# Final state turned by DMA, layer norm one layer earlier, state kept scaled, low part on GpSimd

## The edit

1. The final state, like the states between, is split into two float16 parts, turned by DMA into `fin_hi` and `fin_lo`, and added by four VectorE operations to `x_out`, which is now loaded from `x` by DMA, not copied by ScalarE. TensorE turns only the last graph's final state.
2. The state `hT` is kept times 2^11 (`H_SCALE`).
3. The low part is subtracted by GpSimd, not by VectorE.
4. The layer norm of the next pair moves to items 2 and 3; its low part and the mask stay in items 4 and 5, at their head. In the first item, `ln_scale(1)` of VectorE and `ln_hi(1)` of ScalarE go further back.

```diff
+            def turn_fin(p, m):
+
+                for j in range(DC):
+                    sp.wait_ge(h_hi_ready, halves(p, ITEMS - 2 + m, j))
+                    sp.dma_start_transpose(fin_hi[m][:, j, :, :], hT_hi[m][1][:, j, :]).then_inc(fin_turned[m], 16)
+                    sp.wait_ge(h_lo_ready, halves(p, ITEMS - 2 + m, j))
+                    sp.dma_start_transpose(fin_lo[m][:, j, :, :], hT_lo[m][1][:, j, :]).then_inc(fin_turned[m], 16)
+
+            def load_xo(p, m, first):
+
+                if not first:
+                    sp.wait_ge(stored[m], loads(p - 1))
+                sp.dma_start(x_out[m][:, :, :], graph(x, p, m)).then_inc(xo_loaded[m], 16)
...
+            def update_lo(p, q, j):
+                l, m = q // 2, q % 2
+                pool.wait_ge(h_hi_ready, halves(p, q, j))
+                pool.tensor_tensor(hT_lo[m][(l + 1) % 2][:, j, :], hT[m][:, j, :], hT_hi[m][(l + 1) % 2][:, j, :],
+                                   ALU.subtract).then_inc(h_lo_ready, 1)
+
+            def item(p, q, last):
+                if q < ITEMS - 1 or not last:
+                    update_lo(p, q, 0)
+                if q // 2 == 1 and not last:
+                    rstd(p + 1, q % 2)
+                if q < ITEMS - 1 or not last:
+                    update_lo(p, q, 1)
...
             def item(p, q, first, last):
                 m = q % 2
...
+                if q >= ITEMS - 2 and not last:
+                    act.wait_ge(ln_centered, graphs(p + 1, m))
+                    ln_hi(m)
+                gates(p, q, 0, first, last)
                 if first and q == 0:
                     act.wait_ge(ln_centered, 2)
                     ln_hi(1)
-                if 2 <= q < 4:
-                    copy_x(p, m, first)
-                gates(p, q, 0)
                 if first and q + 1 < LAYERS:
 
                     split_layer(q + 1)
-                gates(p, q, 1)
-                if q >= ITEMS - 2 and not last:
-                    act.wait_ge(ln_centered, graphs(p + 1, m))
-                    ln_hi(m)
+                gates(p, q, 1, first, last)
...
             def add_out(p, m):
 
+                dve.wait_ge(xo_loaded[m], loads(p))
+                dve.wait_ge(fin_turned[m], fin_turns(p))
+                for fin, done in ((fin_hi[m], out_hi_added), (fin_lo[m], out_added)):
+                    if fin is fin_lo[m]:
+                        dve.wait_ge(out_hi_added, DC * graphs(p, m))
+                    for d in range(DC):
+                        part = x_out[m][:, :, d * P:(d + 1) * P]
+                        dve.scalar_tensor_tensor(out=part, in0=fin[:, d, :, :], scalar=1.0 / H_SCALE, in1=part,
+                                                 op0=ALU.mult, op1=ALU.add).then_inc(done, 1)
...
-            def update_lo(p, q, j):
-                l, m = q // 2, q % 2
-                dve.wait_ge(h_hi_ready, splits(p, q, j))
-                dve.scalar_tensor_tensor(out=hT_lo[m][(l + 1) % 2][:, j, :], in0=hT[m][:, j, :], scalar=H_SCALE,
-                                         in1=hT_hi[m][(l + 1) % 2][:, j, :], op0=ALU.mult,
-                                         op1=ALU.subtract).then_inc(h_lo_ready, 1)
...
             def item(p, q, first, last):
                 l, m = q // 2, q % 2
-                ahead = q >= ITEMS - 2 and not last
+                ahead = l == 1 and not last
...
                 if first and q == 0:
+                    dve.wait_ge(ln_rstd_ready, 2)
+                    ln_scale(1)
                     dve.wait_ge(ln_rs_ready, 2)
                     ln_center(1)
...
+                if l == LAYERS - 1 and not last:
+                    dve.wait_ge(adj_loaded[m], loads(p + 1))
+                    make_mask(m)
+                    dve.wait_ge(ln_hi_ready, graphs(p + 1, m))
+                    ln_lo(m)
...
-                if q < 2 and not first:
-
-                    if m == 1:
-                        pe.wait_ge(out_added, 2 * graphs(p - 1, 0))
-                    pe.wait_ge(h_new, halves(p - 1, ITEMS - 2 + m, DC - 1))
-                    turn_out(m)
-
                 if l == 0:
                     pe.wait_ge(mask_ready, graphs(p, m))
...
-            pe.wait_ge(h_new, halves(PAIRS - 1, ITEMS - 2, DC - 1))
-            turn_out(0)
             pe.wait_ge(h_new, halves(PAIRS - 1, ITEMS - 1, DC - 1))
-            pe.wait_ge(out_added, 2 * graphs(PAIRS - 1, 0))
             turn_out(1)
```

More of the change, by code:

```diff
@@ L51, in gnn_kernel @@
     ITEMS = 2 * LAYERS
-    SPLITS = ITEMS - 2
     WCOLS = GATES // 2
@@ L102, in gnn_kernel @@
         x_out = [sb(f"x_out{m}", [P, SC, D], F32) for m in range(2)]
+        fin_hi = [sb(f"fin_hi{m}", [P, DC, SC, P], F16) for m in range(2)]
+        fin_lo = [sb(f"fin_lo{m}", [P, DC, SC, P], F16) for m in range(2)]
         nat_hi = [sb(f"nat_hi{m}", [P, DC, SC, P], F16) for m in range(2)]
@@ L165, in gnn_kernel @@
         stored = [sem(f"stored{m}") for m in range(2)]
-        x_copied = sem("x_copied")
+        xo_loaded = [sem(f"xo_loaded{m}") for m in range(2)]
         mask_ready = sem("mask_ready")
@@ L178, in gnn_kernel @@
         out_turned = sem("out_turned")
+        out_hi_added = sem("out_hi_added")
         out_added = sem("out_added")
         turned = [sem(f"turned{m}") for m in range(2)]
+        fin_turned = [sem(f"fin_turned{m}") for m in range(2)]
         agg_ready = sem("agg_ready")
@@ L212, in halves, with fin_turns @@
             return DC * ITEMS * p + (DC * q + j + 1)
-        def splits(p, q, j):
-            return DC * SPLITS * p + (DC * q + j + 1)
+        def fin_turns(p):
+            return 16 * 2 * DC * (p + 1)
         def turns(p, l):
@@ L241, in load_x @@
             def load_x(p, m):
+                if p > 0:
+                    sp.wait_ge(ln_centered, graphs(p - 1, m))
                 sp.dma_start(x_in[m][:, :, :], graph(x, p, m)).then_inc(x_loaded[m], 16)
@@ L262, in turn_h @@
                 for j in range(DC):
-                    sp.wait_ge(h_hi_ready, splits(p, q, j))
+                    sp.wait_ge(h_hi_ready, halves(p, q, j))
                     sp.dma_start_transpose(nat_hi[m][:, j, :, :],
                                            hT_hi[m][(l + 1) % 2][:, j, :]).then_inc(turned[m], 16)
-                    sp.wait_ge(h_lo_ready, splits(p, q, j))
+                    sp.wait_ge(h_lo_ready, halves(p, q, j))
                     sp.dma_start_transpose(nat_lo[m][:, j, :, :],
                                            hT_lo[m][(l + 1) % 2][:, j, :]).then_inc(turned[m], 16)
+            def turn_fin(p, m):
[8 more added lines that the diff above has]
+                sp.dma_start(x_out[m][:, :, :], graph(x, p, m)).then_inc(xo_loaded[m], 16)
             def pair(p, first=False, last=False):
                 turn_h0(p, 1, first)
+                if first:
+                    load_x(1, 1)
+                else:
+                    turn_fin(p - 1, 1)
                 if not last:
@@ L282, in pair @@
                 for m in range(2):
-                    if not last:
-                        sp.wait_ge(x_copied, graphs(p, m))
-                        load_x(p + 1, m)
+                    load_xo(p, m, first)
                     turn_h(p, 2 + m)
+                    if p + 2 < PAIRS:
+                        load_x(p + 2, m)
                 if not last:
                     turn_h0(p + 1, 0)
+                turn_fin(p, 0)
             w_v = w_t.rearrange("l (c p) d -> p l c d", p=P)
@@ L305, in _ @@
             turn_h0(0, 0, first=True)
+            load_x(1, 0)
             for p in range(PAIRS):
@@ L330, in rstd, with pair @@
                                    ALU.pow).then_inc(ln_rstd_ready, 1)
+            def update_lo(p, q, j):
[10 more added lines that the diff above has]
+                    update_lo(p, q, 1)
+            def pair(p, last=False):
+                for q in range(ITEMS):
+                    item(p, q, last)
             rstd(0, 0)
             rstd(0, 1)
-            rstd(1, 0)
-            rstd(1, 1)
+            pair(0)
             with pool.Fori(1, PAIRS - 1) as p:
-                for m in range(2):
-                    rstd(p + 1, m)
+                pair(p)
+            pair(PAIRS - 1, last=True)
         @block.scalar
@@ L347, in ln_hi, with gates @@
                 act.activation(nat_hi[m][:, :, :, :].rearrange("p d c i -> p (d c i)"), ln_y[m][:, :, :, :].rearrange("p d c i -> p (d c i)"), ACT.Relu).then_inc(ln_hi_ready, 1)
[L349 to L355, removed]
+            def gates(p, q, j, first, last):
                 l, m = q // 2, q % 2
@@ L366, in gates @@
                                scale=gate_unscale[:, 0:1]).then_inc(z_sig, 1)
-                if l < LAYERS - 1:
+                if q < ITEMS - 1 or not last:
                     act.wait_ge(h_new, halves(p, q, j))
-                    act.activation(hT_hi[m][(l + 1) % 2][:, j, :], hT[m][:, j, :], ACT.Copy,
-                                   scale=H_SCALE).then_inc(h_hi_ready, 1)
```

(47 more changed lines are left out.)

## The program it belongs to

```python
def _gru_cell(inp, h, w_ih, w_hh, b_ih, b_hh):
    gi = inp @ w_ih.T + b_ih
    gh = h @ w_hh.T + b_hh
    i_r, i_z, i_n = jnp.split(gi, 3, axis=-1)
    h_r, h_z, h_n = jnp.split(gh, 3, axis=-1)
    r = jax.nn.sigmoid(i_r + h_r)
    z = jax.nn.sigmoid(i_z + h_z)
    n = jnp.tanh(i_n + r * h_n)
    return (1.0 - z) * n + z * h
...
h = jnp.maximum(_layernorm(x, axis=-1), 0.0)
# the graph network, begun with h:
A = (adj != 0).astype(x.dtype)
for i in range(3):
    m = jnp.einsum('bnd,de->bne', h, weight[i])
    aggr = jnp.einsum('bst,bsd->btd', A, m)
    h = _gru_cell(aggr, h, w_ih, w_hh, b_ih, b_hh)
out = x + h
```

## The kernel as it stood

| | before |
|---|---|
| median of 3 runs | 1886.11 us (1886.08 to 1887.16) |
| the profiled execution: time, span | 1886.79 us, 1885.0 us |
| TensorE (PE) busy, share of the span | 1873.0 us, 99% |
| VectorE (DVE) busy | 1140.4 us, 61% |
| ScalarE (ACT) busy | 694.9 us, 37% |
| GpSimd (POOL) busy | 60.6 us, 3% |
| DMA queue, share of 16 engines | 24.8% |
| HBM read, written | 52.70 MB, 16.78 MB |
| low part of the state on VectorE (L502) | 128 x 692 ns |
| tiny power on GpSimd (L329) | 32 x 1855 ns |

### Profiler output for the unedited kernel

How to read it: one execution, slowest core, us unless ns; L and a number is a source line. 1 busy time by engine, 2 the same in 40 slices (tenths; PEclk the granted TensorE clock), 3 DMA queues, 4 the chain that set the end, 5 groups by cost and what they waited for, 6 DMA issues and landing times.

```text
span 1885.0 us, 22872 instructions
## 1 busy us (share of the span) xinstructions
PE 1873.0 (99%) x8795; PEld 868.7 (46%) x8795; DVE 1140.4 (61%) x1909; ACT 694.9 (37%) x978; POOL 60.6 (3%) x42
## 2 busy tenths in 40 slices
PE   9999999999999999999999999999999999999998
PEld 4444444444444444444444444444444444444444
DVE  6565575656656566565565756657565575656654
ACT  4433334333343333433333333333333334333342
POOL 0000000000000000000000000000000000000000
PEclk9999999999999999999999999999999999999999
DMA  4314132131321313222132321313214132141210
GB/s 144 97 23 112 34 90 56 25 108 33 100 50 39 93 40 90 53 66 65 39 95 50 82 52 33 96 49 83 61 22 111 34 89 56 24 110 33 56 29 28
DMA packets 259478, 120.14 MB, mean 64 GB/s; under 512 B 208768, under 2 KB 242816, under 8 KB 259456
## 3 DMA queue, kind: packets, MB, share of 16 engines
q1 hardware_dynamic: 259456, 119.85, 24.8%
HBM read 52.70 MB, written 16.78 MB: 37 GB/s over the span
## 4 chain that ended last, share of the span: by engine, by line
PE 97%; DVE 2%; ACT 0%; DMA 0%; issue 0%; POOL 0%; SPq 0%; DVEq 0%
PE agg_ps L706 9%; PE agg_ps L704 9%; PE r_ps L680 4%; PE z_ps L682 4%; PE r_ps L682 4%; PE in_ps L682 4%; PE z_ps L681 4%; PE in_ps L681 4%; PE r_ps L681 4%; PE z_ps L680 4%; PE in_ps L680 4%; PE z_ps L672 4%; PE r_ps L672 4%; PE hn_ps L672 4%; PE z_ps L671 4%; PE hn_ps L671 4%
## 5 line engine op out<-in xcount | busy, mean ns | idle before, releaser
L476 DVE SCALAR_TENSOR_TENSOR pre_sb<-hn_ps,bhn,r_sb 128x512 f32<-128x512 f32 x192 | 144.2, 751 | 328.9 <-ACT r_sb L358 326.7
L358 ACT ACTIVATE r_sb<-r_ps,bsum,gate_unscale 128x512 f32<-128x512 f32 x192 | 148.2, 772 | 443.9 <-PE r_ps L682 443.9
L362 ACT ACTIVATE n_sb<-pre_sb,bih_sb,gate_unscale 128x512 f32<-128x512 f32 x192 | 156.2, 813 | 383.3 <-DVE pre_sb L480 383.3
L704 PE MATMUL agg_ps<-mask,nat_hi 128*128 128x512 f16 x768 | 291.1, 379 | 0.4 <-DVE mask L456 0.4
L706 PE MATMUL agg_ps<-mask,nat_lo 128*128 128x512 f16 x768 | 291.1, 379 | 0.0
L495 DVE TENSOR_TENSOR dif_sb<-z_sb,dif_sb 128x512 f32<-128x512 f32 x192 | 132.9, 692 | 85.9 <-ACT z_sb L365 72.6
L365 ACT ACTIVATE z_sb<-z_ps,bsum,gate_unscale 128x512 f32<-128x512 f32 x192 | 146.9, 765 | 67.1 <-PE z_ps L682 67.1
L369 ACT ACTIVATE hT_hi<-hT 128x512 f16<-128x512 f32 x128 | 80.6, 630 | 201.3 <-DVE hT L497 201.3
L480 DVE TENSOR_TENSOR pre_sb<-in_ps,pre_sb 128x512 f32<-128x512 f32 x192 | 132.8, 692 | 24.1 <-PE in_ps L682 7.8
L680 PE MATMUL r_ps<-agg_hi,wx_hi 128*128 128x512 f16 x384 | 145.5, 379 | 1.4 <-DVE agg_lo L511 1.4
L670 PE MATMUL r_ps<-hT_hi,wh_hi 128*128 128x512 f16 x384 | 145.5, 379 | 1.0 <-ACT r_sb L358 1.0
(11 more groups left out here) (99 smaller groups left out, 2673.8 us busy)
## 6 DMA issues: line engine op xcount, KB each, us to landing
adj_in<-adj SPq DMA_DIRECT2D x32, 1024.0 KB, 8.0
x_in<-x SPq DMA_DIRECT2D x32, 512.0 KB, 3.8
out<-x_out SPq DMA_DIRECT2D x32, 512.0 KB, 2.9
nat_hi<-hT_hi SPq DMA_TRANSPOSE x128, 2.4
nat_lo<-hT_lo SPq DMA_TRANSPOSE x128, 2.5
w_sb<-w_t SPq DMA_DIRECT2D x3, 256.0 KB, 4.8
wih_sb<-wih_t SPq DMA_DIRECT2D x2, 384.0 KB, 4.4
whh_sb<-whh_t SPq DMA_DIRECT2D x1, 768.0 KB, 7.4
```

The source lines that it names most:

```text
L358: act.activation(r_sb[:, j, :], r_ps[:, :], ACT.Sigmoid, bias=bsum[:, j:j + 1], scale=gate_unscale[:, 0:1]).then_inc(r_sig, 1)
L362: act.activation(n_sb[:, j, :], pre_sb[:, j, :], ACT.Tanh, bias=bih_sb[:, 2 * DC + j:2 * DC + j + 1], scale=gate_unscale[:, 0:1]).then_inc ...
L476: dve.scalar_tensor_tensor(out=pre_sb[:, j, :], in0=hn_ps[:, :], scalar=bhn[:, j:j + 1], in1=r_sb[:, j, :], op0=ALU.add, op1=ALU.mult).the ...
L704: pe.matmul(agg_ps[j][:, :], nat_hi[m][:, j, c, :], mask[m][:, c, :], start=c == 0, stop=False)
```

## On the chip

Run time went down by 1.5%.

The changed kernel takes 1857.25 us (median of four runs, 1856.74 to 1857.52), the kernel before 1886.17 us (1886.08 to 1887.16). The ratio is 0.9845 with a 95% interval of 0.9828 to 0.9862: 28.9 us less. The profiled execution of the changed kernel took 1856.74 us with a span of 1854.9 us.

What follows compares the result with a forecast made beforehand. The prediction took TensorE to bound the kernel, 97% of the chain being its own work. Its terms summed as 1886.1 - 27.0 - 2.5 - 1.0 = 1855.6 us, with a range of 1851 to 1862 us.

Steps and rivals of the forecast that it cites:

- The final state's float32 transposes leave TensorE, 0.87 us for a batch: Between a pair's last gate matmul and the next pair's first aggregation matmul, one batch of eight holds the stream 0.87 us.
- 31 batches, 27.0 us: Final state's transposes on TensorE: of 32 batches 31 go, saving 27.0 us.
- The start, 2.5 us: First item: ScalarE's layer norm high part moves behind the first gates and VectorE loses a low part, saving 2.5 us.
- VectorE's lost low part: First item: VectorE no longer makes a low part; counted within the 2.5 us put on the start.
- The tail, 1.0 us: At the end TensorE no longer waits for VectorE's two additions for the other graph (1.21 us on the chain): 1 us.
- No new wait in the stream: Steady state: GpSimd's low part, its DMA transpose and the final state's transposes hide in the other graph's item, 19 us.
- The way to a slower kernel, 1 us of waiting in each of 96 items: GpSimd's 192 subtractions far longer than VectorE's, or slowing VectorE, delay next operands: about 1952 us; slower given chance 0.04.

## Afterwards

### Why the prediction was right

The forecast was 1855.6 us with a range of 1851 to 1862 us; 1857.25 us were measured. The reading held: TensorE's own stream sets the time, and the gain is what leaves that stream.

- *The final state's float32 transposes leave TensorE, 0.87 us for a batch.* This is the main cause of the gain. From the third item to the last gate matmul the stream shortened by 26.19 us, 0.873 us for each of 30 batches. Putting 30 batches back into the changed kernel, turning a constant that nobody reads, brought 1883.14 us and a stream of 1811.35 us, as before. Leaving them out of the kernel before, with layer norm, low part and state as they were, brought 1860.93 us and a stream of 1785.15 us, as after the change.
- *31 batches, 27.0 us.* The forecast let 31 of the 32 batches leave the stream, one too many. The last pair's batch for its first graph stood at 1875.15 us, behind the last gate matmul, in time in which TensorE then waited 2.74 us for VectorE anyway. Only 30 lay in the stream: 26.2 us.
- *The start, 2.5 us.* 2.6 us were measured, of which 0.2 us are an execution that began earlier (ScalarE's second `agg_hi` starts at 25.87 us before, at 25.68 us after). In the kernel before, the first sigmoid waited behind a high part of the layer norm (1.06 us) and a table load (1.28 us); in the changed kernel the load runs while ScalarE has nothing to do, as the timelines show, the first line from the kernel before, the others from the changed kernel:

```profile
33.80 0.78 ACT L358 ACTIVATE r_sb<-r_ps,bsum,gate_unscale 128x512 f32<-128x512 f32 x1
...
26.30 1.28 ACT L392 ACT_TABLE_LOAD   x1
30.86 0.78 ACT L392 ACTIVATE r_sb<-r_ps,bsum,gate_unscale 128x512 f32<-128x512 f32 x1 [3.28 <-PE r_ps L722]
...
36.35 0.63 ACT L405 ACTIVATE hT_hi<-hT 128x512 f16<-128x512 f32 x1 [1.61 <-DVE hT L544]
36.88 1.04 ACT L387 ACTIVATE nat_hi<-ln_y 128x1024 f16<-128x1024 f32 x1
```

  The first sigmoid starts at 30.86 us, where it had started at 33.80 us, and TensorE no longer waits for it. With the old order of the first item put back into the changed kernel, the third item started 1.88 us later, in a single run. The forecast also counted on VectorE's lost low part. In the new order it gave nothing: with the low part back on VectorE the kernel took 1857.48 us, and the third item started no later. About half a microsecond of the start (2.62 less 0.19 and 1.88) is left over. TensorE's waits in the first two items of the kernel before:

```profile
PE r_ps L680 <- DVE agg_lo L511: 1.4, 1, 1.4
PE r_ps L670 <- ACT r_sb L358: 1.0, 1, 1.0
PE agg_ps L704 <- DVE mask L456: 0.4, 1, 0.4
```

  In the changed kernel with the old order put back, the wait for the mask is not among them, so the new order is not what removed it. Whether VectorE's lost low part did was not tried by itself.
- *The tail, 1.0 us.* 1.3 us were measured: the last batch no longer waits for the other graph's additions (2.74 us before), but for its own state (2.32 us).
- *No new wait in the stream.* Right. The low part takes longer on GpSimd (1157 for 692 ns), but it has room. Timeline of one half of an item in the changed kernel, all engines but TensorE:

```profile
416.52 0.69 DVE L544 SCALAR_TENSOR_TENSOR hT<-n_sb,dif_sb 128x512 f32<-128x512 f32 x1
...
417.24 0.63 ACT L405 ACTIVATE hT_hi<-hT 128x512 f16<-128x512 f32 x1 [1.68 <-DVE hT L544]
...
417.95 1.15 POOL L360 TENSOR_TENSOR hT_lo<-hT,hT_hi 128x512 f16<-128x512 f32 x1 [10.77 <-ACT hT_hi L405]
...
419.14 1.26 SPq L272 DMA_TRANSPOSE nat_lo<-hT_lo  x1
```

  The low part's DMA is issued 2.6 us after the state's addition began and lands 2.5 us later by the page's median, some 5 us in all. The other graph's item, 88 steps of 0.216 us or 19.0 us, lies between this item and the one that reads it.
- *The way to a slower kernel, 1 us of waiting in each of 96 items.* It would have needed subtractions several times longer than VectorE's, or a VectorE slowed by them. VectorE's operations of the cell kept their lengths (690 to 692 ns for `dif_sb`), and TensorE had three waits in all. But this was hardly put to the test: those `dif_sb` operations, with both inputs in SBUF, never ran beside a subtraction, which waits for the state that they lead to.

The medians' gain (28.9 us) is smaller than the 30.5 us of the sum by 1.6 us: 0.8 us are the batch that was not in the stream, and the rest, not traced further, is of the size by which executions of one kernel differ (1856.74 to 1857.52 us).

### What to carry to other kernels

Where one engine is 97% of the chain and waits only at the two ends, price a change by what leaves that engine's stream, and count only the instructions that stand between two others of it; one that stands ahead of a wait is free already, as the last pair's first batch was here. Freeing another engine was worth nothing in the stream: 110.8 us of work moved back to VectorE left the time where it was. It may still be needed as room, for work such as the new additions and the layer norm in other items. Moving the transposes from TensorE to DMA cost nothing here, where a way of some 5 us had a whole item of other work, 19 us, to hide in.

### What the runs showed of the hardware

GpSimd and VectorE can slow each other, and whether they do depends on which operations meet. In the changed kernel one meeting shows it: a layer norm low part in the first item, with both inputs in SBUF, took 1.33 us for 1.22, with 0.26 us of a subtraction beside it. With the old order of the first item put back, a subtraction that began beside such a low part took 1.41 us for 1.16, and the mask, which began beside that subtraction, took 2.18 us for 1.22. Each time the operation that began second was the longer one. Most meetings cost nothing: 93 of the 192 operations `pre_sb<-hn_ps,bhn,r_sb` of the changed kernel, whose first input is TensorE's result in PSUM, ran 0.5 us beside a subtraction and took 0.75 us, as in the kernel before. One of them:

```profile
436.94 1.16 POOL L360 TENSOR_TENSOR hT_lo<-hT,hT_hi 128x512 f16<-128x512 f32 x1 [10.77 <-ACT hT_hi L405]
437.57 0.75 DVE L524 SCALAR_TENSOR_TENSOR pre_sb<-hn_ps,bhn,r_sb 128x512 f32<-128x512 f32 x1 [0.87 <-ACT r_sb L392]
```

The 32 masks of the changed kernel took 1.21 to 1.22 us, but none of them met a subtraction. The Trainium skill, page "GPSIMD Engine Reference", section "Key points", says that GpSimd shares its SBUF interfaces with VectorE, with contention where VectorE is in a two-port mode or has two SBUF inputs. The stretched low part and the `pre_sb` operations agree with that; whether the mask ran in a two-port mode no run here shows.

The last batch of transposes ran at two speeds. In the changed kernel it waited 2.3 us and then took 1.97 us, with a granted clock of 0.50 (the 1.2 GHz level):

```profile
1846.00:1849.00 3.00, 0.68 (x4) 0.19 (x3) 2.08 (x3) 1.25 (x2) 0.00 (x0) 0.93 0.23 75
1849.00:1854.00 5.00, 1.79 (x8) 1.39 (x8) 1.38 (x2) 0.00 (x0) 0.00 (x0) 0.50 0.30 103
```

(Stretch, its length, busy time of TensorE, its weight loads, VectorE, ScalarE and GpSimd, granted clock, DMA share, GB/s.) In the changed kernel with 30 purposeless batches put back it waited 2.3 us too but took 1.09 us, after three microseconds in which the clock still was 1.00. The batch differs by 0.9 us between these executions, the whole tail by about 0.5 us (8.77 and 8.2 us). The longer wait did not go with the lower clock in every run: with the low part back on VectorE the batch waited 2.6 us and took 1.10 us, and in the kernel before it waited 2.7 us and took 1.94 us.
